# Decoder layer on eight cores: context keys projected earlier, two tiles transposed in a row, weight scaling and clipping reordered

## The chip, the cores and the metric

The kernel runs on the 8 cores of one Trainium2 chip. Every core runs the same program on its own 16 of 128 positions; no core waits for another. The metric is the device time in microseconds of the slowest core; lower is better. Engines are named as in the profile: PE (TensorE matmul), PEld (its weight loads), DVE (VectorE), ACT (ScalarE), POOL (GpSimd), SP (SyncE, which issues most DMAs).

## The reference

One decoder layer on x of shape 16 x 128 x 128. What is computed, cut to the parts that matter:

```
x = x + attn(layernorm(x))          # fast-weight memory, 16 heads of 64, then w_o and a layer norm with gain and bias
x = x + cross(layernorm(x), ctx)    # 16 heads of 8, keys/values from ctx_1024, additive bias, mask, softmax, W_O
x = x + ffn(layernorm(x))           # gate, up, down: ternary weights, activations rounded to 8 bits

scale = 1.0 / clip(mean(abs(w)), 1e-5)
wq    = clip(round(w * scale), -1.0, 1.0) / scale      # the weights of the ffn
T     = einsum('bhqd,bhkd->bhqk', Q, K) / sqrt(8) + bias, masked
out   = einsum('bhqk,bhkd->bhqd', softmax(T), V)
```

In the cross attention each of the 16 steps attends over the 128 positions; the queries come from the new x (called x1), the keys and values from the context, which does not depend on x.

## The kernel before

Each core holds 256 tokens, as two tiles of 128 rows (`TILES` = 2). The program is written by hand, one instruction stream per engine, joined by semaphores; the order on each engine is the order of the lines. PSUM has eight banks, and a table (`bank_uses`, L61) says in which order the named uses take a bank; `take`, `filled`, `freed` and `drained` wait and signal by it.

The stages around the change:

- DVE solves the memory's recurrence by substitution in two halves and ends each with a transpose into `wt` (L1120). PE then weighs the values with it: `weigh(0)` and `weigh(1)` (L471, matmuls at L478). Ahead of this and between the two PE projects the context in four blocks: keys `context_keys(n)` (L428, matmuls L432) and values `context_values(n)` (L436, L440). ACT copies them out with `copy_keys(n)` (two copies, L691) and `copy_context_values(n)` (L697).
- PE broadcasts the sums of the absolute weights (`wmean`, L486) and the query mask (`mq`, L488). DVE's `mean_weights` makes the scale of the three ffn weights from them; ACT multiplies each (`scale_weights(k)`, L731, which also rounds by adding a large constant), DVE clips it (`clip_weights(k)`, L1173), ACT subtracts the constant and writes bf16 (`round_weights(k)`, L740).
- DVE, with POOL for the inverse standard deviations (L842), makes the new x and its normalised form `x1n` (L984), one tile after the other. PE transposes each tile (L501), ACT copies it to `x1T` (`turned_rows(j)`, L736), PE multiplies with the query weights (L506), DVE adds bias and mask (`queries(j)`, L1208).
- `place(u)` spreads the queries of one unit (two steps, `UT` = 2, eight units) over the heads into `Qx`, two operations: units 0, 1, 4, 5 on DVE (L1223), units 2, 3, 6, 7 on POOL (L906).
- For each unit: PE `scores(u)` (L532), DVE `largest(u)` (L1232), ACT `exps(u)` (four exponentials with sums, L763), DVE `invert_sums(u, n)` for each half (L1239), POOL divides each half (`divide_probs`, L895), PE transposes (`turn_probs(u)`, L546), ACT `copy_probs(u)` (L772), PE `weigh_values(u)` (L561), DVE `own_heads(u)`. POOL's order is `place(2)`, `place(3)`, divides of unit 0, divides of unit 1, `place(6)`, divides of unit 2, `place(7)`, divides of units 3 and on. The loop over i on DVE sets the order of these with `clip_weights(2)` and `place(4)`, `place(5)`.
- `keep_warm(n, bank)` (L359) issues n matmuls of a matrix of ones that nobody reads; an f32 matmul is two passes in the trace.

Of the kernel before, what the change touches and what calls it, by code (L numbers as in the profile page):

```python
# [21 lines left out]
P = 128  # L22
# [9 lines left out]
TILES = TOK // P  # L32
# [29 lines left out]
def bank_uses():  # L62

    uses = [(("xT", 0), 6), (("xT", 1), 7), (("beta",), 6)]
    uses += [(("v", 0), 7), (("v", 1), 6), (("vo", 0, 0), 0), (("vo", 0, 1), 1), (("v", 2), 7),
# [3 lines left out]
    number, table = {}, {}  # L69
    for use, bank in uses:  # L70
        number[bank] = number.get(bank, 0) + 1
        table[use] = (bank, number[bank])
    return table


def decoder_layer(nc, x, ctxT, fside, mask, mask_q, wqk, wv, wbeta, wo, ln_g, ln_b, xbo, xcols, xw,
                  fw, ident, lay, order, tri, out):
    USE = bank_uses()
    with ExitStack() as stack:
# [103 lines left out]
        ps = stack.enter_context(nc.psum_tensor("ps", [P, 8, 512], F32))  # L183
        p_qk = ps[:, 0:2, :]
        p_att = [ps[:, 6 + g, 0:D] for g in range(NG)]
        p_x1T, p_xq = ps[:, 3, 0:P], [ps[:, k, 0:2 * P].rearrange("p (a n) -> p a n", a=2) for k in (7, 6)]
        p_s = [ps[:, 4:6, 0:UT * NB], ps[:, 6:8, 0:UT * NB]]
        p_pt = ps[:, 0:2, :]
        p_pv = [ps[:, k, 0:UT * Q4 * B].rearrange("p (k h b) -> p k h b", k=UT, h=Q4) for k in (2, 3)]
# [146 lines left out]
        def _(pe):  # L336
# [19 lines left out]
            def keep_warm(n, k=4):  # L356

                for _ in range(n):
                    nc.tensor.matmul(ps[:, k, 0:P], ones[:, :], ones[:, :], start=True, stop=True)  # L359
# [68 lines left out]
            def context_keys(n):  # L428

                o = take(("xk", n))  # L430
                for k, q in enumerate(GROUP):
                    mm = nc.tensor.matmul(o[32 * k:32 * k + 32], xw_s[:, 1, 32 * q:32 * q + 32], ctx_s[:, 512 * n:512 * n + 512],  # L432
                                          start=True, stop=True)
                produced(mm, ("xk", n))
# [36 lines left out]
            def weigh(c):  # L471

                pe.wait_ge(wt_ready, c + 1)
                for g in range(NG):
                    for e in range(2):
                        for q in range(PC):
                            b = PC * g + q
                            mm = nc.tensor.matmul(p_att[g][32 * q:32 * q + 32],  # L478
                                                  wt[:, c, B * e + 2 * b:B * e + 2 * b + 2, :].rearrange("p b t -> p (b t)"),
                                                  VO[c][:, e, b, :], start=(c == 0 and e == 0), stop=(c == NC - 1 and e == 1))  # L480
                    if c == NC - 1:
                        mm.then_inc(att_full, 1)

            weigh(0)
            pe.wait_ge(wsum_ready, 3)
            produced(nc.tensor.matmul(take(("wmean",))[:, 0:3], ones[:, :], wsum[:, :], start=True, stop=True), ("wmean",))  # L486
            pe.wait_ge(mqf_ready, 1)
            produced(nc.tensor.matmul(take(("mq",))[:, 0:TOK], ones[0:1, :], mq_f[:, :], start=True, stop=True), ("mq",))  # L488
            context_keys(2)
            weigh(1)  # L490
            context_values(2)
            context_keys(3)
            context_values(3)
            drained(pe, ("wmean",))
            keep_warm(3 * WARM, 2)
            pe.wait_ge(mq_ready, 1)


            for j in range(TILES):
                pe.wait_ge(x1n_ready, j + 1)  # L500
                nc.tensor.transpose(p_x1T, x1n[:, j, :], id_s[:, :]).then_inc(x1T_full, 1)  # L501
                keep_warm(WARM, 2)
                pe.wait_ge(x1T_ready, j + 1)
                pe.wait_ge(wq_ready, 4)
                for a in range(2):
                    mm = nc.tensor.matmul(p_xq[j][:, a], wq_g[:, a, :], x1T[:, P * j:P * j + P], start=True, stop=True)  # L506
                mm.then_inc(xq_full, 1)
# [138 lines left out]
        def _(act):  # L646
# [41 lines left out]
            def copy_keys(n):  # L688
                filled(act, ("xk", n))
                for a in range(2):  # L690
                    last = nc.scalar.activation(Kx[a][:, 4 * n:4 * n + 4, :].rearrange("p t k -> p (t k)"),  # L691
                                                bank(("xk", n)), ACT.Identity, bias=xc_g[:, 1:2])
                freed(last, ("xk", n))

            def copy_context_values(n):
                filled(act, ("xv", n))
                freed(nc.scalar.activation(Vx[:, 4 * n:4 * n + 4, :].rearrange("p t f -> p (t f)"),  # L697
                                           bank(("xv", n)), ACT.Copy), ("xv", n))
# [23 lines left out]
                nc.scalar.activation(fw_b[:, k, :], fw_f[:, k, :], ACT.Abs, accum_out=wsum[:, k:k + 1]).then_inc(wsum_ready, 1)  # L722
            copy_keys(1)
            copy_context_values(1)
            act.wait_ge(ones_set, 1)
            nc.scalar.activation(bv[:, :], ones[:, :], ACT.Identity, scale=xc_s[:, 2:3]).then_inc(bv_ready, 1)
            filled(act, ("mq",))
# [2 lines left out]
            def scale_weights(k):  # L730
                nc.scalar.activation(fw_f[:, k, :], fw_f[:, k, :], ACT.Identity, bias=round_s[:, 0:1],  # L731
                                     scale=wsc[:, k:k + 1]).then_inc(fw_rounded, 1)

            def turned_rows(j):
                act.wait_ge(x1T_full, j + 1)
                nc.scalar.activation(x1T[:, P * j:P * j + P], p_x1T, ACT.Copy).then_inc(x1T_ready, 1)  # L736

            def round_weights(k):
                act.wait_ge(fw_clipped, k + 1)
                nc.scalar.activation(fw_b[:, k, :], fw_f[:, k, :], ACT.Copy, bias=-ROUND).then_inc(fw_ready, 1)  # L740

            copy_keys(2)
            act.wait_ge(wsc_ready, 1)
            act.wait_ge(wsum_ready, 3)
            act.wait_ge(const_set, CONSTS)
# [2 lines left out]
            scale_weights(1)  # L748
            copy_keys(3)
            copy_context_values(3)  # L750
            turned_rows(0)
            scale_weights(2)
            turned_rows(1)
            round_weights(0)
            round_weights(1)
# [203 lines left out]
        def _(dve):  # L959
# [210 lines left out]
            def clip_weights(k):  # L1170

                dve.wait_ge(fw_rounded, k + 1)
                nc.vector.tensor_scalar(fw_f[:, k, :], fw_f[:, k, :], ROUND + 1.0, ROUND - 1.0, ALU.min, ALU.max).then_inc(fw_clipped, 1)  # L1173
# [39 lines left out]
            clip_weights(0)  # L1213
            dve.wait_ge(q_bias_ready, 4)
            queries(0)
            clip_weights(1)
            queries(1)
            dve.wait_ge(qraw_ready, TILES)
            dve.wait_ge(q_sel_ready, 8)
# [1 line left out]
            def place(u):  # L1221
                for a in range(2):
                    nc.vector.tensor_tensor(*placing(a, UT * u, UT * u + UT), ALU.mult).then_inc(qx_dve, 1)  # L1223

            place(0)
            place(1)

            def largest(u):
# [90 lines left out]
                                               op0=ALU.mult, op1=ALU.add).then_inc(dn_added, 1)  # L1319

            for i in range(UNITS + 3):
                if 1 <= i <= UNITS:
                    invert_sums(i - 1, 0)
                if i < UNITS:
                    largest(i)
                if i == 1:
                    clip_weights(2)
                if i in (1, 2):
                    place(3 + i)
                if 1 <= i <= UNITS:  # L1330
                    invert_sums(i - 1, 1)
                if i == UNITS + 1:
                    quantise_rows(0)
                if i >= 3:
                    own_heads(i - 3)
                if i == UNITS - 1:
                    sum_stats(0)
                if i == UNITS:
                    largest_row(0)
# [84 lines left out]
```

## Time and profile before

| | us |
|---|---|
| median of 2 runs | 92.6 (92.09 to 93.11) |
| the profiled execution | 93.03 |
| its span, slowest core (core 3) | 91.2 |
| spans of its eight cores | 89.1 to 91.2 |

| engine, core 3 | busy us | share of span |
|---|---|---|
| PE | 76.3 | 84% |
| DVE | 67.0 | 73% |
| ACT | 58.9 | 65% |
| POOL | 32.0 | 35% |

A span runs from a core's first to its last instruction; the time of the execution has about 1.8 us more around it. Positions in the trace are microseconds from the start of the core's span. A row of a timeline merges like instructions that follow each other: start, length, engine, line, operation, output and inputs, count, and in brackets the idle time before it with what ended it.

### The profile page before, as it was taken

What the parts mean: (1) busy time and instruction counts of PE and PEld (TensorE: products, weight loads), DVE (VectorE), ACT (ScalarE), POOL (GpSimd) and SP (SyncE); (2) the same over time, 40 slices, a digit from 0 to 9 for tenths busy, and PEclk for the clock granted to TensorE, in tenths of its full rate; (3) what the DMA queues carried; (4) which work ended last, traced back from release to release, by engine and by line L of the source; (5) the groups of instructions that cost most, each with busy time, mean ns of one, the idle gap of its engine ahead of it and who ended that gap; (6) DMA issues with size and microseconds to landing.
All of it is one profiled execution on the core that took longest, in us unless ns stands there. A gap on an engine that the chain in (4) does not pass through costs nothing.

```text
span 91.2 us, 2768 instructions; the slowest of 8 cores (89.1 to 91.2 us)
## 1 busy us (share of the span) xinstructions
PE 76.3 (84%) x1012; PEld 56.8 (62%) x1012; DVE 67.0 (73%) x248; ACT 58.9 (65%) x178; POOL 32.0 (35%) x111
## 2 busy tenths in 40 slices
PE   5999988999979679987899987759978798866770
PEld 5998656889866544844645877546755674653630
DVE  0691255658999999999988859594577779678951
ACT  0502688777599457849969754498699994624440
POOL 3391018400580000000002520858958844447020
PEclk9999999999999999999999999995799999999999
DMA  1699335589820000000031030000000000000000
GB/s 46 141 189 275 151 92 164 117 335 200 294 100 0 7 0 0 7 0 7 0 90 40 0 92 34 0 0 7 0 0 0 7 0 4 7 0 0 0 29 29
DMA packets 3727, 5.62 MB, mean 62 GB/s; under 512 B 1353, under 2 KB 2554, under 8 KB 3586
## 3 DMA queue, kind: packets, MB, share of 16 engines
q1 hardware_dynamic: 3536, 5.37, 20.5%
q8 instruction: 8, 0.13, 0.6%
q10 hardware_dynamic: 178, 0.07, 0.3%
q14 instruction: 5, 0.04, 0.1%
HBM read 5.29 MB, written 0.16 MB: 60 GB/s over the span
## 4 chain that ended last, share of the span: by engine, by line
PE 38%; DVE 38%; ACT 13%; issue 6%; POOL 2%; DVEq 0%; ACTq 0%
PE ps L359 9%; PE ps L352 7%; ACT pb L763 6%; PE ps L546 4%; DVE pr_s L1101 4%; DVE yt L1110 4%; ACT feat L661 3%; PE ps L532 3%; DVE gh L1017 2%; PE ps L372 2%; PE ps L478 2%; PE ps L561 2%; DVE small L1068 2%; DVE KQ L1288 2%; DVE mx L1232 1%
## 5 line engine op out<-in xcount | busy, mean ns | idle before, releaser
L359 PE MATMUL ps<-ones 128*128 128x128 f32 x106 | 17.3, 317 | 1.0 <-DVE ones L987 1.0
L359 PEld LDWEIGHTS ps<-ones 128*128 128x128 f32 x106 | 16.0, 229 | 1.5 <-DVE ones L987 1.0
L763 ACT ACTIVATE pb<-ps,mx 128x128 f32<-128x128 f32 x32 | 11.4, 380 | 2.4 <-DVE mx L1232 2.3
L842 POOL TENSOR_TENSOR rstd<-mv,half 128x1 f32<-128x1 f32 x6 | 3.4, 565 | 25.9 <-DVE mv L977 25.9
L999 DVE SCALAR_TENSOR_TENSOR KQ<-feat 128x512 f32<-128x512 f32 x8 | 5.5, 692 | 7.5 <-ACT feat L661 7.5
L661 ACT ACTIVATE feat<-ps 128x512 f32<-128x512 f32 x16 | 8.4, 590 | 2.8 <-PE ps L352 2.8
L895 POOL TENSOR_TENSOR pb<-pb,rden 128x256 f32<-128x256 f32 x14 | 8.6, 620 | 2.9 <-DVE rden L1239 2.6
L352 PE MATMUL ps<-xT,wqk_s 128*128 128x256 f32 x32 | 8.5, 398 | 1.0 <-ACT feat L661 0.8
L372 PE MATMUL ps<-KQ 64*128 64x80 f32 x128 | 8.5, 277 | 0.5 <-issue 0.4
L372 PEld LDWEIGHTS ps<-KQ 64*128 64x128 f32 x128 | 7.7, 187 | 1.4 <-issue 1.1
L532 PE MATMUL ps<-Kx,Qx 64*64 64x128 f32 x128 | 5.8, 302 | 2.8 <-ACT pb L763 2.3
L352 PEld LDWEIGHTS ps<-xT,wqk_s 128*128 128x128 f32 x32 | 5.5, 189 | 3.1 <-ACT feat L661 1.5
L763 ACT ACTIVATION_READ_ACCUMULATOR pb<-ps,mx 128x1 f32 x32 | 7.0, 220 | 0.0
L422 PE MATMUL ps<-wo_s,VT 64*32 64x128 f32 x256 | 5.3, 274 | 1.9 <-issue 1.0
L532 PEld LDWEIGHTS ps<-Kx,Qx 64*64 64x64 f32 x128 | 3.9, 146 | 4.5 <-issue 2.3
L546 PE MATMUL ps<-id_s,pb 128*128 128x128 f32 x32 | 6.2, 312 | 0.5 <-POOL pb L895 0.4
L669 ACT ACTIVATE DG<-ps 32x128 f32<-32x128 f32 x24 | 6.3, 263 | 0.2
L422 PEld LDWEIGHTS ps<-wo_s,VT 64*32 64x32 f32 x256 | 3.7, 105 | 4.1 <-issue 4.0
L772 ACT ACTIVATE pt<-ps 128x512 f32<-128x512 f32 x8 | 4.8, 602 | 1.7 <-PE ps L546 1.7
L1239 DVE RECIPROCAL rden<-rs 128x2 f32<-128x2 f32 x16 | 2.5, 161 | 4.6 <-ACT pb L763 4.6
L691 ACT ACTIVATE Kx<-ps,xc_g 128x512 f32<-128x512 f32 x8 | 5.0, 683 | 1.1 <-PE ps L432 1.1
L1232 DVE TENSOR_REDUCE mx<-ps 128x4 f32<-128x512 f32 x8 | 5.5, 683 | 0.2 <-PE ps L532 0.2
(152 smaller groups left out, 161.4 us busy)
## 6 DMA issues: line engine op xcount, KB each, us to landing
ctx_s<-in_ctxT SPq DMA_DIRECT2D x1, 1024.0 KB, 9.0
fw_f<-in_fw SPq DMA_DIRECT2D x1, 768.0 KB, 6.5
wqk_s<-in_wqk SPq DMA_DIRECT2D x2, 256.0 KB, 5.5
wqk_s<-in_wqk SPq DMA_DIRECT2D x1, 512.0 KB, 7.5
wv_s<-in_wv SPq DMA_DIRECT2D x1, 512.0 KB, 7.9
wo_s<-in_wo SPq DMA_DIRECT2D x1, 512.0 KB, 3.6
Kx<-in_fside SPq DMA_DIRECT2D x8, 64.0 KB
xw_s<-in_xw SPq DMA_DIRECT2D x1, 256.0 KB, 9.2
```

Of the source, the lines that this page charges most:

```text
L352: mm = nc.tensor.matmul(p_qk[:, u % 2, TOK * a:TOK * a + TOK], wqk_s[:, u, a, :], xT[:, :], start=True, stop=True)
L359: nc.tensor.matmul(ps[:, k, 0:P], ones[:, :], ones[:, :], start=True, stop=True)
L372: mm = nc.tensor.matmul(o[:, e, k, :], KQ[r, c, b, 0:PC].rearrange("p u a t -> p (u a t)"), KQ[r, c, b, :, 1, :], start=True, stop=True)
L422: mm = nc.tensor.matmul(o[e][32 * u:32 * u + 32, D * b:D * b + D], VT[r, PC * c + u, m:m + 2 * T], wo_s[r, PC * c + u, :], start=True, sto ...
L532: mm = nc.tensor.matmul(o[to:to + 64, a, NB * k:NB * k + NB], Qx[a][r, t].rearrange("p h b -> p (h b)"), Kx[a][r, t, :], start=True, stop= ...
L546: mm = nc.tensor.transpose(p_pt[:, u % 2, P * i:P * i + P], pb[:, u % 2, i, :], id_s[:, :])
L661: nc.scalar.activation(dst[:, u % 2, :].rearrange("p (b a t) -> p a b t", a=2, t=T), src, function).then_inc(done, 1)
L669: last = nc.scalar.activation(*gram_rows(n, k), ACT.Copy)
L763: last = nc.scalar.activation(pb[:, u % 2, i, :], p_s[u % 2][:, i // 2, P * (i % 2):P * (i % 2) + P], ACT.Exp, bias=mx[:, u % 2, i:i + 1], ...
L895: nc.gpsimd.tensor_tensor(pb[:, u % 2, i], pb[:, u % 2, i], rden[:, u % 2, i].unsqueeze(2).broadcast_to([P, 2, NB]), ALU.mult).then_inc(pn ...
L999: nc.vector.scalar_tensor_tensor(out=KQ[:, u // PC, :, u % PC].rearrange("p b a t -> p b (a t)"), in0=ex[:, u % 2, :].rearrange("p (b n) - ...
L1232: nc.vector.tensor_reduce(mx[:, u % 2, :].rearrange("p (e t) -> p e t", e=2), p_s[u % 2].rearrange("p e (t k) -> p e t k", k=NB), AX_X, AL ...
```

## The change

PE: `context_keys(2)` runs ahead of `weigh(0)` and no longer between the query mask's broadcast and `weigh(1)`. Ten warm matmuls instead of six stand before the transposes of `x1n`. Both tiles are transposed one behind the other, into two banks, and the query matmuls follow in a second loop; the two warm matmuls behind each transpose are gone.

ACT: `copy_keys(2)` moves ahead of the copies of `bv` and `mq`; `scale_weights(2)` moves from between the two `turned_rows` to ahead of them.

DVE: `clip_weights(1)` moves from between `queries(0)` and `queries(1)` to between `place(0)` and `place(1)`. In the loop over units `largest(1)` stands ahead of `invert_sums(0, 0)`; the other units keep their order.

The core of the diff:

```diff
-             (("xv", 0), 4), (("vo", 3, 0), 2), (("vo", 3, 1), 3), (("xk", 1), 5), (("xv", 1), 0), (("wmean",), 2), (("mq",), 3),
-             (("xk", 2), 1), (("xv", 2), 4), (("xk", 3), 5), (("xv", 3), 0)]
+             (("xv", 0), 4), (("vo", 3, 0), 2), (("vo", 3, 1), 3), (("xk", 1), 5), (("xv", 1), 0), (("xk", 2), 1), (("wmean",), 2), (("mq",), 3),
+             (("xv", 2), 4), (("xk", 3), 5), (("xv", 3), 0)]
...
-        p_x1T, p_xq = ps[:, 3, 0:P], [ps[:, k, 0:2 * P].rearrange("p (a n) -> p a n", a=2) for k in (7, 6)]
+        p_x1T, p_xq = [ps[:, k, 0:P] for k in (3, 2)], [ps[:, k, 0:2 * P].rearrange("p (a n) -> p a n", a=2) for k in (7, 6)]
...
+            context_keys(2)
             weigh(0)
...
-            context_keys(2)
             weigh(1)
...
-            keep_warm(3 * WARM, 2)
+            keep_warm(5 * WARM, 2)
             pe.wait_ge(mq_ready, 1)
 
 
             for j in range(TILES):
                 pe.wait_ge(x1n_ready, j + 1)
-                nc.tensor.transpose(p_x1T, x1n[:, j, :], id_s[:, :]).then_inc(x1T_full, 1)
-                keep_warm(WARM, 2)
+                nc.tensor.transpose(p_x1T[j], x1n[:, j, :], id_s[:, :]).then_inc(x1T_full, 1)
+            for j in range(TILES):
                 pe.wait_ge(x1T_ready, j + 1)
                 pe.wait_ge(wq_ready, 4)
...
             copy_context_values(1)
+            copy_keys(2)
             act.wait_ge(ones_set, 1)
...
-            copy_keys(2)
             act.wait_ge(wsc_ready, 1)
...
+            scale_weights(2)
             turned_rows(0)
-            scale_weights(2)
             turned_rows(1)
...
             queries(0)
-            clip_weights(1)
             queries(1)
...
             place(0)
+            clip_weights(1)
             place(1)
...
             for i in range(UNITS + 3):
+                if i == 1:
+                    largest(i)
                 if 1 <= i <= UNITS:
                     invert_sums(i - 1, 0)
-                if i < UNITS:
+                if i < UNITS and i != 1:
                     largest(i)
```

## Rows read from the trace of the kernel before

**Rows 1.** Spans and mean granted TensorE clock: the slowest core and core 7
```profile
core 3: 91.2 us, clock 0.981
...
core 7: 90.4 us, clock 1.000
```

**Rows 2.** The page: granted clock in 40 slices (tenths), and the chain by engine
```profile
PEclk9999999999999999999999999995799999999999
...
PE 38%; DVE 38%; ACT 13%; issue 6%; POOL 2%; DVEq 0%; ACTq 0%
```

**Rows 3.** Timeline of PE, core 3, 42 to 60 us
```profile
43.76 1.08 PE L478 MATMUL ps<-VO,wt 128*32 128x128 f32 x32 [0.93 <-DVE wt L1120]
...
45.71 1.07 PE L432 MATMUL ps<-ctx_s,xw_s 128*32 128x512 f32 x8
46.80 1.08 PE L478 MATMUL ps<-wqk_s,wt 128*32 128x128 f32 x32
...
50.89 1.50 PE L359 MATMUL ps<-ones 128*128 128x128 f32 x12
52.87 0.30 PE L501 MATMUL ps<-id_s,x1n 128*128 128x128 f32 x1 [0.48 <-DVE x1n L984]
...
54.09 0.27 PE L501 MATMUL ps<-id_s,x1n 128*128 128x128 f32 x1
...
54.73 0.71 PE L506 MATMUL ps<-x1T,wq_g 128*128 128x128 f32 x4
...
56.82 1.22 PE L532 MATMUL ps<-Kx,Qx 64*64 64x128 f32 x32 [0.48 <-DVE Qx L1223]
...
59.93 0.67 PE L532 MATMUL ps<-Kx,Qx 64*64 64x128 f32 x16 [1.25 <-ACT pb L763]
```

**Rows 4.** Timeline of DVE, core 3, 45 to 62 us
```profile
45.69 1.05 DVE L1120 STREAM_TRANSPOSE wt<-wf 128x512 f32<-128x512 f32 x1
...
53.16 0.35 DVE L984 TENSOR_SCALAR x1n<-xs,mv,rstd 128x128 f32<-128x128 f32 x1 [0.43 <-POOL rstd L842]
...
54.87 0.42 DVE L1173 TENSOR_SCALAR fw_f<-fw_f 128x512 f32<-128x512 f32 x1
55.48 0.61 DVE L1208 SCALAR_TENSOR_TENSOR qraw<-ps,q_bias,mq 128x128 f32<-128x128 f32 x2 [0.19 <-PE ps L506]
56.12 1.19 DVE L1223 TENSOR_TENSOR Qx<-qraw,q_sel 128x128 f32<-128x128 f32 x4
57.55 0.69 DVE L1232 TENSOR_REDUCE mx<-ps 128x4 f32<-128x512 f32 x1 [0.24 <-PE ps L532]
...
59.20 0.67 DVE L1232 TENSOR_REDUCE mx<-ps 128x4 f32<-128x512 f32 x1
...
60.75 0.21 DVE L1239 RECIPROCAL rden<-rs 128x2 f32<-128x2 f32 x2
...
61.47 0.95 DVE L1223 TENSOR_TENSOR Qx<-qraw,q_sel 128x128 f32<-128x128 f32 x2
```

**Rows 5.** Timeline of ACT, core 3: first turned tile, scaling of weights 2, first probabilities
```profile
53.21 0.28 ACT L736 ACTIVATE x1T<-ps 128x128 f32<-128x128 f32 x1 [1.27 <-PE ps L501]
53.39 0.80 ACT L731 ACTIVATE fw_f<-fw_f,round_s,wsc 128x512 f32<-128x512 f32 x1
...
62.33 0.60 ACT L772 ACTIVATE pt<-ps 128x512 f32<-128x512 f32 x1 [0.40 <-PE ps L546]
```

**Rows 6.** Timeline of POOL, core 3: first queries placed, second divide
```profile
57.48 1.94 POOL L906 TENSOR_TENSOR Qx<-qraw,q_sel 128x128 f32<-128x128 f32 x4 [4.36 <-DVE Qx L1223]
...
60.98 1.28 POOL L895 TENSOR_TENSOR pb<-pb,rden 128x256 f32<-128x256 f32 x2 [0.99 <-DVE rden L1239]
```

**Rows 7.** Timeline of POOL, core 7: first and last of five in a row
```profile
62.68 0.61 POOL L895 TENSOR_TENSOR pb<-pb,rden 128x256 f32<-128x256 f32 x1 [0.31 <-DVE rden L1239]
...
66.28 2.63 POOL L895 TENSOR_TENSOR pb<-pb,rden 128x256 f32<-128x256 f32 x4
```

More of the change, by code:

```diff
@@ L735, in turned_rows @@
                 act.wait_ge(x1T_full, j + 1)
-                nc.scalar.activation(x1T[:, P * j:P * j + P], p_x1T, ACT.Copy).then_inc(x1T_ready, 1)
+                nc.scalar.activation(x1T[:, P * j:P * j + P], p_x1T[j], ACT.Copy).then_inc(x1T_ready, 1)
             def round_weights(k):
```

## The prediction

> **What bounds the kernel now.** I read the spans of all cores first. The slowest core (3) spans 91.2 us at a mean granted clock of 0.981, core 7 spans 90.4 at 1.000 [rows 1]. The clock row of the page says where core 3 lost it: two of 40 slices of 2.28 us, from about 61.6 us on, at 0.5 and 0.7, that is TensorE at 1.2 GHz for a while, everything else at 2.4 [rows 2]. The chain that ended last is then shared by PE and DVE at 38% each with ACT at 13%: no engine is the bound everywhere, so each edit has to be priced by what waits for it. The change touches 42 to 62 us, and I read the timelines of PE, DVE, ACT and POOL there.
>
> The reader should see four stretches. (a) Up to 46.74 DVE's substitution sets the pace: its last transpose `wt` starts at 45.69 and takes 1.05, and `weigh(1)` starts on PE at 46.80; PE itself had come free just then, `context_keys(2)` having run from 45.71 for 1.07 [rows 3, 4]. (b) Then DVE and POOL normalise until the second `x1n` ends at 53.16 + 0.35 = 53.51 [rows 4]. (c) From there a relay: transpose, copy on ACT, query matmuls, `queries` on DVE, `place`, scores, `largest`. (d) From 58.3 ACT's exponentials, with POOL dividing the probabilities: each engine nearly full.
>
> **Context keys 2 ahead of the first weighing.** PE stands idle for 0.93 us before `weigh(0)` at 43.76 [rows 3]; eight matmuls of `context_keys(2)` take 1.07, so `weigh(0)` is pushed by about 0.15. What follows it (the two small broadcasts) is needed by DVE only at 46.77, so that is covered, with about 0.8 us to spare. The place that `context_keys(2)` leaves becomes idle: `weigh(1)` then waits for `wt` alone, whose end is 46.74. Today it starts 0.06 after that end; `weigh(0)`, which really waited, started 0.15 after the end of its own transpose. So the move buys between 0 and minus 0.09; I take **+0.05 us** (a small loss). Without its cover it would cost 1.07. On ACT the copy of these keys moves ahead as well, in front of items that waited for PE; the first weight scaling may start earlier, but the item behind it waits for PE's next values, so nothing comes of it. SP's second batch of side rows waits for keys 3 as before, whose copy moves by the same 0.05.
>
> **Transposes in a row, ten warm matmuls instead of six.** Today the first transpose of `x1n` starts at 52.87 after 0.48 us of idle, and the second only at 54.09, behind four warm passes and the first queries, though its `x1n` was ready at 53.51: it is 0.58 late [rows 3, 4]. The warm matmuls (two passes each, 12 passes in 1.50, so 0.11 from start to start) started at 50.89; 20 passes keep PE until about 50.89 + 0.05 + 20 x 0.11 = 53.15. The first transpose is thus 0.3 later than today, the second starts at 53.51 + 0.14 = 53.65. From a transpose to its query matmuls today takes 54.73 - 54.09 = 0.64, and from these to `queries(1)` 55.48 - 54.73 = 0.75. First tile: 53.15 + 0.64 = 53.79. Second: 53.65 + 0.64 = 54.29, but the first tile's four passes (0.71, of which the last 0.15 overlap what follows) hold PE until about 54.35; 54.35 + 0.75 = 55.10. `queries(0)` starts at about 53.79 + 0.75 = 54.54 and lasts 0.61, so `queries(1)` starts at about 55.15 to 55.2 where it started at 55.48: **-0.3 us** (between -0.1, if the warm matmuls run longer than their spacing says, and -0.35). The scaling of weights 2 (0.80) leaves the relay: it goes into the 1.27 us in which ACT waited for the first transpose [rows 5]. It cost nothing where it was either, since the copy behind it still waited for PE.
>
> **Clip 1 behind `place(0)`.** It stood between the two `queries` with DVE waiting another 0.19 behind it [rows 4], so removing it there frees nothing by itself; with the second queries arriving earlier it would have begun to cost. Behind `place(0)` it costs in full: 0.41 between the two halves of `place`. The four `place` operations take 1.19 together. So `place(1)` ends at 55.8 + 0.59 + 0.41 + 0.6 = 57.4, as today (56.12 + 1.19 = 57.31). Scores 0 start 0.3 earlier, but they are needed by `largest(0)`, and DVE stands in `place(1)` until 57.4. Thus `largest(0)` moves from 57.55 to about 57.45, **-0.1 us**, and POOL's `place(2)`, which waits for `place(1)` (57.48 today [rows 6]), moves by nothing, perhaps +0.05. This is where most of the 0.3 goes.
>
> **`largest(1)` ahead of the first inversion.** Today it starts at 59.20, behind a reciprocal that waits for ACT's first exponentials, and ends at 59.87; it could start at 57.55 + 0.69 = 58.24, right behind `largest(0)`. Then ACT need not wait for it, and clip 2, `place(4)` and the second inversion, today in a row behind it until 60.75, follow sooner [rows 4]. The first inversion stays where it was (POOL is in `place(2)` and `place(3)` until 57.48 + 1.94 = 59.42 anyway [rows 6]). Clip 2 then starts near 59.05 and `place(4)` near 59.45, and the second inversion near 60.1 instead of 60.8; POOL's divide behind it (60.98 today [rows 6]) is 0.7 earlier, and `copy_probs(0)` on ACT, which waited 0.40 for it at 62.33 [rows 5], meets ACT free at about 61.6: up to -0.65 there. One row speaks against the whole of it. `place(5)`, beside POOL's divides, took 0.95 for two operations where `place(0)` and `place(1)`, with POOL idle, took 0.60 for two [rows 4]; in the new order `place(4)` lies beside POOL's divide, so I add 0.3 to it: the second inversion is 0.4 earlier, not 0.7, and `place(5)` and the last inversion of unit 1, 0.2 to 0.4 earlier. The Trainium skill, SBUF — State Buffer, "Who interferes with whom", says that a VectorE instruction with two SBUF inputs contends with a GpSimd instruction that reads SBUF. By that rule the gain at the inversion would be 0.4, without it 0.7.
>
> **Where that gain ends.** In the undisturbed core 7 POOL works without a pause from 62.68 to 66.28 + 2.63 = 68.91: divide, `place(6)`, two divides, `place(7)`, four divides [rows 7]. That queue starts with the last inversion of unit 1. So what arrives at unit 3 and after is the gain of that inversion, 0.2 to 0.4, whatever ACT gained before. I take **-0.3 us** for the stage, the 0.1 of the item before included. Both ends: nothing (POOL's start at `place(2)` rules and contention takes the rest) and -0.7 (ACT rules).
>
> **Sum.** The profiled execution took 93.03 us, its slowest core 91.2, 1.8 lie around it. With -0.3 it is 92.7. The median shown is 92.6 (92.09 and 93.11): the profiled one is like the slower of the two, and 90.4 + 1.8 = 92.2 is near the faster, which suggests that the fast one had no core at the lower clock. From the median: 92.6 - 0.3 = **92.3 us**.
>
> **Rivals.**
> 1. *The gain stops at POOL.* `place(2)` starts no earlier, and if contention delays it as well, everything from unit 2 on arrives as today. Time 92.6. For it: POOL is without a pause in rows 7. Against: POOL waited 0.99 before 60.98, so its queue isn't full there.
> 2. *The lower clock disappears.* Core 3 falls to 1.2 GHz after PE had 1.25 us idle before scores 2 and further gaps until 61.6 [rows 2, 3]; core 7, same program, same gaps, doesn't. The new order closes the gap before the transposed probabilities by 0.4 or more. If no core falls, the 0.8 between core 3 and core 7 is gone too in executions like the profiled one, half of that in a median of such mixtures: 92.3 - 0.4 to 92.3 - 0.8, so 91.5 to 91.9. The skill, TensorE: Matmul & The Clock Gate, "What's actually happening", says the monitor's window runs free of the kernel's start; by that, which cores fall is a matter of phase, as cores 3 and 7 look.
> 3. *The lower clock comes more often* (the other side). The change makes new gaps in PE: about 0.9 before `weigh(1)`, 0.1 to 0.4 around the transposes, where eight warm passes go away, and 0.35 to 0.45 between scores 0 and 1, in front of the old 1.25. If that drops the clock on a core that keeps it today, or earlier, while the relay still hangs on PE, one more low stretch costs about 0.8 (rows 1): 92.3 + 0.8 = 93.1, slower than before. It decides once nearly every execution has such a core, since half of them seem to have one already.
> 4. *The warm matmuls overrun.* Bounded above: 0.3 of delay on the first transpose. It would need 0.6 to undo the second tile's gain, then 92.6 as in rival 1.
>
> **Chances.** Forecast (around 92.3) 0.45; rivals 1 and 4 together 0.2; rival 2 0.2; rival 3 0.12; the rest outside. The range reaches from the low end of rival 2 to rival 3: 91.4 to 93.1. A measurement of this kernel tells about 2% from no change; 2% is 1.85 us, below 90.75 or above 94.45, and no case reaches either. Faster by over 2%: 0.07; within: 0.9; slower: 0.03.
>
> **What the new profile would show.** Right: PE idle before `weigh(1)` for about 0.9 with `weigh(1)` still 0.1 to 0.15 after `wt`; the second transpose 0.14 after the second `x1n`; `queries(1)` 0.3 earlier relative to `wt`, `largest(0)` only 0.1 earlier; the second inversion 0.4 or more earlier; POOL without a pause afterwards, `copy_probs(3)` some 0.3 earlier. Wrong: `largest(0)` earlier by 0.3 (clip 1 hidden), a granted clock of 1.0 on all cores, or one under 1.0 before 58 us.

## The result: slower, 94.3 us against a forecast of 92.3

| | us |
|---|---|
| kernel after, median of 11 runs | 94.31 (93.69 to 94.6) |
| kernel before, median of the 10 runs of the same comparison | 94.04 (92.09 to 95.46) |
| ratio after to before | 1.0193 (95%: 1.0142 to 1.0244) |
| profiled execution after, and its span (core 5) | 94.11, 92.3 |

In some runs, whatever the kernel, cores of a die are slower at a lower clock (five of the ten of before, 94.78 to 95.46; the other five have a median of 92.44), and every ratio, range and count below leaves such runs out. The ratio says 1.4% to 2.4% slower, so the sign is sure, while it stays open whether the change costs more or less than 2%.

The spans and granted clocks of the cores come first, as before. Two of the eight cores are shown.

```profile
core 1: 88.3 us, clock 1.000
...
core 5: 92.3 us, clock 0.962
```

Core 1 is faster than every core of before (89.1 at best), and it is the only one at full clock: the other seven lie between 0.958 and 0.962 and span 90.2 to 92.3. Two rows of the page of core 5 answer to [rows 2], the granted clock in 40 slices and the chain by engine.

```profile
PEclk9999999999999999999985999999999999999579
...
PE 39%; DVE 34%; ACT 14%; issue 9%; POOL 2%; DVEq 0%; ACTq 0%
```

The low slices of before were one place, at about 62 to 66 us. Now there are two others: slices 21 and 22 (46 to 51 us), and 38 and 39 (85 to 90 us). The windows of 2 us of core 5 show them (the second ends in the window 88 to 90, at 0.84); the columns are busy us of PE, PEld, DVE, ACT and POOL with the number of instructions in brackets, then the granted clock, the DMA share and GB/s.

```profile
46.00:48.00 2.00, 1.27 (x33) 1.07 (x34) 1.63 (x7) 1.43 (x4) 0.00 (x0) 0.92 0.28 88
48.00:50.00 2.00, 2.00 (x12) 1.72 (x16) 1.76 (x9) 0.15 (x1) 0.54 (x1) 0.50 0.10 25
50.00:52.00 2.00, 2.00 (x13) 0.62 (x6) 1.83 (x8) 1.62 (x3) 1.19 (x2) 0.73 0.00 0
...
84.00:86.00 2.00, 1.50 (x10) 1.02 (x10) 1.75 (x4) 1.46 (x4) 0.41 (x3) 0.81 0.00 0
86.00:88.00 2.00, 2.00 (x11) 2.00 (x11) 1.57 (x5) 0.60 (x1) 0.48 (x2) 0.50 0.00 0
```

A granted clock of 0.50 is 1.2 GHz. What ran in it is in the timeline of PE, core 5, answering to [rows 3].

```profile
43.60 1.08 PE L478 MATMUL ps<-VO,wt 128*32 128x128 f32 x32 [0.24 <-DVE wt L1120]
...
46.73 1.08 PE L478 MATMUL ps<-wqk_s,wt 128*32 128x128 f32 x32 [1.10 <-DVE wt L1120]
47.74 2.07 PE L440 MATMUL ps<-xw_s,ctx_s 128*128 128x128 f32 x8
49.74 1.71 PE L432 MATMUL ps<-ctx_s,xw_s 128*32 128x512 f32 x8
51.38 1.16 PE L440 MATMUL ps<-xw_s,ctx_s 128*128 128x128 f32 x8
52.38 2.40 PE L359 MATMUL ps<-ones 128*128 128x128 f32 x20
54.61 0.38 PE L501 MATMUL ps<-id_s,x1n 128*128 128x128 f32 x2
```

And the same of core 1, whose clock stayed at 1.000:

```profile
45.21 1.08 PE L478 MATMUL ps<-wqk_s,wt 128*32 128x128 f32 x32 [1.10 <-DVE wt L1120]
46.22 1.16 PE L440 MATMUL ps<-xw_s,ctx_s 128*128 128x128 f32 x8
47.31 1.06 PE L432 MATMUL ps<-ctx_s,xw_s 128*32 128x512 f32 x8
48.30 1.16 PE L440 MATMUL ps<-xw_s,ctx_s 128*128 128x128 f32 x8
49.30 2.40 PE L359 MATMUL ps<-ones 128*128 128x128 f32 x20
51.53 0.27 PE L501 MATMUL ps<-id_s,x1n 128*128 128x128 f32 x1
51.97 0.33 PE L501 MATMUL ps<-id_s,x1n 128*128 128x128 f32 x1 [0.16 <-DVE x1n L984]
```

The gap that the moved keys leave is there, 1.10 us, on both cores, and both start `weigh(1)` 0.06 after the end of `wt`. On core 5 the next eight passes of values then take 2.07 instead of 1.16 and the eight of keys 1.71 instead of 1.06: 0.91 + 0.65 = **1.56 us** later. The third block of values is at full clock again, but the delay stays, since twenty warm passes stand behind it. The second tile's `x1n` was ready at 53.44; its transpose waits until after 54.61. On four other cores (0, 2, 3 and 6) the clock falls as `weigh(1)` begins or just before, so that `weigh(1)` itself takes 1.91 to 1.94 instead of 1.08; on all seven `place(0)`, below, comes out within 0.12.

DVE shows where the delay arrives. Its rows of core 5, first `wt`, then the two halves of `place` around clip 1 (answering to [rows 4]; L1222 was L1223):

```profile
45.63 1.04 DVE L1120 STREAM_TRANSPOSE wt<-wf 128x512 f32<-128x512 f32 x1
...
57.22 0.64 DVE L1222 TENSOR_TENSOR Qx<-qraw,q_sel 128x128 f32<-128x128 f32 x2
57.77 0.42 DVE L1173 TENSOR_SCALAR fw_f<-fw_f 128x512 f32<-128x512 f32 x1
58.11 0.64 DVE L1222 TENSOR_TENSOR Qx<-qraw,q_sel 128x128 f32<-128x128 f32 x2
58.67 0.68 DVE L1232 TENSOR_REDUCE mx<-ps 128x4 f32<-128x512 f32 x1
```

To set kernels side by side I count from the end of the second `wt` (45.63 + 1.04 = 46.67 here). `place(0)` starts at 57.22 - 46.67 = +10.55, where it was +9.38 before (56.12 - 46.74). The table gives such distances in us, each from the start of the first such instruction; "end" is the span's end.

| | place(0) | largest(0) | copy_probs(0) | copy_probs(7) | end |
|---|---|---|---|---|---|
| before, core 7, no low stretch | +9.38 | +10.81 | +15.38 | +28.56 | +43.55 |
| before, core 3, low at 60 to 66 | +9.38 | +10.81 | +15.59 | +29.48 | +44.46 |
| after, core 1, no low stretch | +8.98 | +10.44 | +14.92 | +28.09 | +43.15 |
| after, core 5, low twice | +10.55 | +12.00 | +16.48 | +29.65 | +45.63 |

In one trace the change is thus two things at once. Core 1 against core 7: the new order **gains 0.40**. Core 5 against core 1: the first low stretch **costs 1.57** at `place(0)`, which is carried whole to `copy_probs(7)` (1.56), and the second low stretch costs 45.63 - 43.15 - 1.56 = **0.92** more. The profiled executions close with this: 92.3 - 91.2 = 1.1 in the slowest core's span, 94.11 - 93.03 = 1.08 in their times.

The second stretch is at the tail. PE of core 5, then of core 1:

```profile
82.61 0.33 PE L584 MATMUL ps<-id_s,yq 128*128 128x128 f32 x1 [1.23 <-DVE yq L1282]
...
85.24 0.67 PE L612 MATMUL ps<-fw_b,hT 128*128 128x128 bf16 x4 [0.50 <-ACT hT L791]
85.71 2.87 PE L359 MATMUL ps<-ones 128*128 128x128 f32 x12
```

```profile
79.54 0.33 PE L584 MATMUL ps<-id_s,yq 128*128 128x128 f32 x1 [1.23 <-DVE yq L1282]
...
82.17 0.56 PE L612 MATMUL ps<-fw_b,hT 128*128 128x128 bf16 x4 [0.49 <-ACT hT L791]
82.56 1.56 PE L359 MATMUL ps<-ones 128*128 128x128 f32 x12
```

It follows a gap of 1.23 us that both cores have and that before had too. The twelve warm passes at 1.2 GHz take 1.3 us more, and what the kernel still needs stands behind them.

### The profile page after: what moved, and what is told of

It is laid out like the page before. It is cut to its first block, busy times and chain, and to the rows that moved or that the text cites. A ratio compares the mean times of both kernels' runs of the same rounds, so it can differ in the third digit from the quotient of the medians.

```text
span 92.3 us, 2768 instructions; the slowest of 8 cores (88.3 to 92.3 us)
## 1 busy us (share of the span) xinstructions
PE 77.4 (84%) x1012; PEld 57.9 (63%) x1012; DVE 67.6 (73%) x248; ACT 58.7 (64%) x178; POOL 31.8 (34%) x111
## 4 chain that ended last, share of the span: by engine, by line
PE 39%; DVE 34%; ACT 14%; issue 9%; POOL 2%; DVEq 0%; ACTq 0%
PE ps L359 12%; PE ps L352 7%; ACT pb L763 6%; DVE yt L1110 4%; DVE pr_s L1101 4%; PE ps L440 3%; ACT feat L661 3%; DVE gh L1017 2%; PE ps L546 2%; DVE Qx L1222 2%; DVE wt L1120 2%; PE ps L372 2%; PE ps L432 2%; DVE small L1068 2%; PE ps L532 1%
## 5 line engine op out<-in xcount | busy, mean ns | idle before, releaser
L359 PE MATMUL ps<-ones 128*128 128x128 f32 x106 | 18.1, 331 | 1.0 <-DVE ones L987 1.0
L359 PEld LDWEIGHTS ps<-ones 128*128 128x128 f32 x106 | 17.0, 243 | 1.5 <-DVE ones L987 1.0
L532 PE MATMUL ps<-Kx,Qx 64*64 64x128 f32 x128 | 5.3, 281 | 3.1 <-ACT pb L763 2.2
L440 PEld LDWEIGHTS ps<-xw_s,ctx_s 128*128 128x128 f32 x32 | 4.7, 225 | 2.7 <-issue 2.7
L906 POOL TENSOR_TENSOR Qx<-qraw,q_sel 128x128 f32<-128x128 f32 x8 | 4.1, 546 | 5.9 <-DVE Qx L1222 5.9
L546 PE MATMUL ps<-id_s,pb 128*128 128x128 f32 x32 | 5.6, 287 | 0.4 <-POOL pb L895 0.3
```

Of the source, the lines that this page charges most:

```text
L440: mm = nc.tensor.matmul(o[:, P * k:P * k + P], ctx_s[:, 512 * n + P * k:512 * n + P * k + P], xw_s[:, 2, :], start=True, stop=True)
L532: mm = nc.tensor.matmul(o[to:to + 64, a, NB * k:NB * k + NB], Qx[a][r, t].rearrange("p h b -> p (h b)"), Kx[a][r, t, :], start=True, stop= ...
L546: mm = nc.tensor.transpose(p_pt[:, u % 2, P * i:P * i + P], pb[:, u % 2, i, :], id_s[:, :])
```

## The experiments

The gap theory (G in the expectations): the idle stretch ahead of `weigh(1)` brings the clock down, and all of the loss follows from that; the rest of the change is a gain. Its rivals: the loss is in the order itself (W: the ten warm matmuls and the transposes in a row; V: clip 1 or `largest(1)` in the way on DVE), or the keys' place matters for another reason than the clock. Two letters more, O and C, stand for the gain of the rest: by O it comes from the order itself, by C from a clock that no longer falls. Besides ratios I count low stretches: by the windows, a core with one has a mean granted clock of about 0.98, with two about 0.96, so the mean clock of a core tells how many it had, though not where. Not counted is a fall in the last 2 or 3 us of the span, which most cores show in every kernel: it comes when PE has no matmul left (in the filled kernel below, core 0: last matmul until 87.38, granted clock 0.61 in 88 to 90) and leaves a mean of 0.992 or more.

**Keys 2 back in their old place, all else as after.** Their copy on ACT and their entry in the bank table go back too.

```diff
-            context_keys(2)
             weigh(0)
...
+            context_keys(2)
             weigh(1)
```

> The changed kernel with context keys 2 put back behind the query mask's broadcast (PE, ACT and the bank table as before); all other edits stay. Theory G (the gap): PE's 1.10 us of idle before the second weighing, which the move made, drops the clock to 1.2 GHz between 46 and 52 us; with the gap gone the granted clock is 1.0 there, the low stretch near the end goes too or not (open), and the time is 0.2 to 0.5 under the kernel before: ratio 0.994 to 0.998. Theory W (ten warm matmuls and the transposes in a row are too much for PE): nothing changes, ratio 1.015 to 1.02. Theory V (the new order on DVE costs): the same, 1.015 to 1.02.

Measured: 0.9849 of before (0.9778 to 0.9919), runs 91.58 to 92.67, faster than any of the theories said (0.994 to 0.998 by G). Of 56 core executions 48 had no low stretch and 8 had one; after had none on 3 of 96, one on 15 and two on 78. In the profile no core is low at 46 to 51 us, `place(0)` is at +8.98 or +8.99 on all eight, and the end at +43.1 but for cores 5 to 7, low at 82 to 86, at +43.8 to +44.1. So one moved group of matmuls turns a gain of some 1.5% into a loss of some 1.9%.

**Only the keys' move on the kernel before.**

> The kernel before with only the move of context keys 2 (PE, ACT, bank table). Theory G: the same idle of 1.1 us before the second weighing and the same low clock at 46 to 52 us on most cores, ratio 1.005 to 1.015: less than the whole change, since only six warm matmuls stand behind the late context values. Theories W and V: ratio 0.995 to 1.005, clock as before.

Measured: 1.0099 (1.0053 to 1.0144), slower, as expected by G. Low stretches: none on 3 core executions, one on 19, two on 50. PE of core 0:

```profile
47.00 1.08 PE L478 MATMUL ps<-wqk_s,wt 128*32 128x128 f32 x32 [1.11 <-DVE wt L1120]
48.01 2.08 PE L440 MATMUL ps<-xw_s,ctx_s 128*128 128x128 f32 x8
50.02 1.75 PE L432 MATMUL ps<-ctx_s,xw_s 128*32 128x512 f32 x8
```

The same picture without anything else of the change. But `place(0)` is at +10.25 to +10.31, at most 0.93 later than before, not 1.57: with six warm matmuls in front of the transposes there was slack (0.48 us in [rows 3]) that took up part of the 1.56.

**After, with four warm matmuls in the gap.** They read and write nothing that matters; the bank's last reader, a copy on ACT, is waited for.

```diff
+            drained(pe, ("xv", 0))
+            keep_warm(4, 4)
             weigh(1)
```

> The changed kernel with four warm matmuls (eight passes, 0.89 us) in the idle time ahead of the second weighing; nothing else differs. Theory G: granted clock 1.0 from 44 to 55 us on every core, ratio to the kernel before 0.99 to 0.998. Theories W and V: ratio 1.015 to 1.02. If the place of the keys mattered for another reason than the clock, this kernel stays slow and e1 is fast.

Measured: 0.9868 (0.9807 to 0.9929), a little under the expected 0.99 to 0.998, all runs at 91.7 to 91.83. Of 32 core executions 30 had no low stretch. PE of core 3:

```profile
45.66 1.16 PE L359 MATMUL ps<-ones 128*128 128x128 f32 x8
46.84 1.08 PE L478 MATMUL ps<-wqk_s,wt 128*32 128x128 f32 x32
47.85 1.16 PE L440 MATMUL ps<-xw_s,ctx_s 128*128 128x128 f32 x8
48.94 1.07 PE L432 MATMUL ps<-ctx_s,xw_s 128*32 128x512 f32 x8
```

The keys stay moved, the gap is gone, and so is the loss; its distances are those of the experiment with the keys back (+8.98, end +43.1). The place of the keys as such is worth nothing that these distances show; the gap is the cause. This is the run that tells the two apart.

**After, with six warm matmuls instead of ten.**

```diff
-            keep_warm(5 * WARM, 2)
+            keep_warm(3 * WARM, 2)
```

> The changed kernel with six warm matmuls ahead of the transposes instead of ten. Theory G: the low clock stays, but PE reaches the first transpose 8 passes (0.9 us) sooner where it is late, so ratio 1.005 to 1.012. Theory W: the loss is gone, ratio 0.995 to 1.0. Theory V: 1.015 to 1.02.

Measured: 1.0026 (0.9969 to 1.0082), no difference from before; 1.005 to 1.012 was expected. Low stretches: none on 8, one on 40, two on 32 of 80 core executions, so the first one still comes nearly always. One core of the profile, 5, had none; its wait ahead of `weigh(1)` was 0.80 where the other seven waited 1.09 to 1.11. Its `place(0)` is at +8.91. The others are at +9.61 to +9.70. The low stretch thus costs about 0.75 there with six and 1.57 with ten: half of the price was the four extra warm matmuls, issued behind late work. At full clock they cost 8.98 - 8.91 = 0.07. The profile also tells something of the second low stretch. Of the cores with a first one here and with the keys' move alone, the nine that ended `wt` by 46.31 us have the second too, and the six that ended it at 46.47 or later don't.

**Three parts alone on the kernel before.** The relay alone (ten warm matmuls, transposes in a row, scaling 2 ahead of both):

> The kernel before with only the relay's edits: both transposes in a row, ten warm matmuls ahead of them, scaling of weights 2 ahead. The first test left ratio 0.985 for all edits but the keys. Theory O (the order itself gives it): the relay brings queries(1) 0.3 us forward, clip 1 still lies between the queries and now costs up to 0.4, so the ratio is 0.997 to 1.003 and half of the cores still fall to 1.2 GHz once. Theory C (most of the 0.985 is the clock): the same if the relay doesn't touch the gap of 1.25 us ahead of scores 2; the shares of cores without a low stretch tell, half as before. If the relay is what keeps the clock up, nearly all cores stay at 1.0 and the ratio is 0.99.

One of its four runs is left (92.76), so there is no ratio. In its profile (95.05) cores 0, 2, 4, 6 and 7 had no low stretch: `place(0)` at +9.31 or +9.32, end at +43.49 to +43.56, where the five such cores of before are at +9.37 or +9.38 and +43.55 to +43.63. That is a gain of 0.06 at both.

DVE's part alone (clip 1 between the two `place`, `largest(1)` ahead):

> The kernel before with only the order on DVE: clip 1 between the halves of place, largest(1) ahead of the first inversion. Theory O: ratio 0.993 to 0.998, half of the cores still fall. Theory C: the gap ahead of scores 2 shrinks from 1.25 to 0.92 us, most cores keep 2.4 GHz from 58 to 66 us, ratio 0.985 to 0.992.

0.9892 (0.9863 to 0.9922); `place(0)` +9.38, `largest(0)` +10.84, `copy_probs(0)` +15.32, end +43.46 to +43.54 on cores without a low stretch: 0.05 to 0.1 at the end.

`largest(1)` ahead alone:

```diff
+                if i == 1:
+                    largest(i)
                 if 1 <= i <= UNITS:
                     invert_sums(i - 1, 0)
-                if i < UNITS:
+                if i < UNITS and i != 1:
                     largest(i)
```

> The kernel before with only largest(1) ahead of the first inversion. Theory O: ratio 0.994 to 0.998; by my sum in the prediction this edit alone gives 0.2 to 0.4 us of the 0.3 forecast. Theory C: PE's gap ahead of scores 2 stays near 1.25 less 0.1, so if the clock hangs on that gap, the share of cores that fall stays at half and the ratio is 0.995 or more; if it hangs on the later gap (before the second pair of transposed probabilities), which this edit closes, most cores stay up and the ratio is 0.985 to 0.99.

0.9871 (0.9842 to 0.9900); second inversion +13.79 (0.22 earlier than before), `copy_probs(0)` +15.16, end +43.37: 0.2 at full clock. Both ratios say more than 0.05 and 0.2 of 92.6 (0.1% and 0.2%). The profiles show one reason: none of their 16 cores is low at 60 to 66 us any more, where three of the eight of before were.

Relay and DVE's part together give 0.40 to 0.43 at full clock, more than the two by themselves (0.06, and 0.05 to 0.1). The relay alone brings the second query matmuls early to a DVE that is still in clip 1; DVE's part alone takes the clip away from there, and DVE then waits 0.52 instead of 0.19 for these matmuls. So neither moves `place(0)` by more than 0.06, and both together move it by 0.40. Clip 1 between the two `place` costs 0.03 at `largest(0)`. It costs more behind it: POOL's `place(2)` starts at +11.09 instead of +10.74, `place(4)` on DVE, now beside it, takes 1.23 instead of 0.98, and the second inversion is at +13.95 instead of +13.79 (DVE's part against `largest(1)` alone, core 1 of both).

**The kernel before with its own gap filled** (four more warm matmuls ahead of scores 2):

```diff
-                    keep_warm(3 - i, 2)
+                    keep_warm(6 if i == 1 else 1, 2)
```

> The kernel before with four more warm matmuls (eight passes, 0.89 us) in the gap of 1.25 us ahead of scores 2; no work is moved. Theory C: no core falls to 1.2 GHz between 58 and 66 us any more, the time is 0.4 to 0.8 us under the kernel before, ratio 0.991 to 0.996: the price of that low stretch by itself, averaged over runs. Theory O: ratio 1.0. If the warm matmuls hold up scores 2, ratio over 1.0.

0.9908 (0.9872 to 0.9944), on two runs (92.07 and 92.4), at the edge of the expected 0.991 to 0.996. PE of core 5 of the profile (94.25) waits 0.36 ahead of scores 2 where it waited 1.25:

```profile
57.62 1.60 PE L359 MATMUL ps<-ones 128*128 128x128 f32 x12
59.59 0.67 PE L532 MATMUL ps<-Kx,Qx 64*64 64x128 f32 x16 [0.36 <-ACT pb L763]
```

No core is low at 60 to 66. But `largest(1)` alone got rid of the same stretch with the wait still at 1.25 (its core 4, below), and closed only the smaller one behind it, ahead of the turned probabilities, to 0.20. So it is not this one gap by itself that decides: with 0.2 less idle time behind it the stretch was gone as well.

```profile
58.39 0.67 PE L532 MATMUL ps<-Kx,Qx 64*64 64x128 f32 x16 [1.25 <-ACT pb L763]
...
59.89 0.44 PE L546 MATMUL ps<-id_s,pb 128*128 128x128 f32 x2 [0.20 <-POOL pb L895]
```

**The tail's gap filled too.** Fourteen warm matmuls instead of ten before the last `turn_rows(1)`, on top of the filled kernel and of the one with the keys back:

```diff
-            keep_warm(5 * WARM)
+            keep_warm(7 * WARM)
             turn_rows(1)
```

> The changed kernel with the gap ahead of the second weighing filled as in e3, and fourteen warm matmuls instead of ten in the ffn, ahead of the second tile's transpose, where PE stood idle for 1.23 us. If the low stretch at 82 to 86 us comes from that gap, no core has one any more and the time is at or below e3's, ratio to the kernel before 0.98 to 0.987; if it doesn't, some cores still have it and the time is e3's within 0.3%. If the four overrun the transpose, 0.2 us later than e3.

> Context keys 2 back in their place (as e1) and fourteen warm matmuls in the ffn. e1 had the late low stretch on 8 of 56 cores in undisturbed runs, each 0.8 us longer. Filled: none, ratio 0.978 to 0.985, best of all kernels here together with e9. If it is not from that gap: as e1, 0.985.

0.9896 (0.9860 to 0.9933), runs 91.59 to 91.89, and 0.9863 (0.9798 to 0.9928), three runs, 91.07 to 91.65; both ratios are just above the expected ones (0.98 to 0.987, 0.978 to 0.985). No low stretch on any of 56 and 24 core executions. PE of core 1 of the second kernel, where it waited 1.23 (the first row shows the last 22 of the 28 warm passes):

```profile
77.75 2.62 PE L359 MATMUL ps<-ones 128*128 128x128 f32 x22
80.71 0.33 PE L584 MATMUL ps<-id_s,yq 128*128 128x128 f32 x1 [0.34 <-DVE yq L1282]
```

By their medians (91.69 and 91.36) these are the fastest kernels here, and they beat both before and after. Against the same kernels without the tail's warm matmuls (0.9868 and 0.9849, measured beside other runs of before) the intervals overlap: what the runs do show is that low stretches no longer occur.

**How much filling is enough: two warm matmuls instead of four.**

> The changed kernel with two warm matmuls (four passes, 0.44 us) ahead of the second weighing, so that some 0.65 us stay idle. The changed kernel itself is at 1.019 with 1.10 us idle, the filled one at 0.987. If any idle there is enough: near 1.01 to 1.02 and low stretches at 46 to 50 us on most cores. If it goes by how much is idle: few cores or none, 0.985 to 0.995.

0.9908 (0.9867 to 0.9948), as expected if it goes by how much is idle, runs 91.61 to 92.35; 58 of 64 core executions had no low stretch. PE of core 5:

```profile
45.74 0.71 PE L359 MATMUL ps<-ones 128*128 128x128 f32 x4
46.91 1.08 PE L478 MATMUL ps<-wqk_s,wt 128*32 128x128 f32 x32 [0.46 <-DVE wt L1122]
```

With a wait of 0.46 nearly every core keeps its clock, with one of 1.10 nearly every one loses it.

**The kernel before with `largest(1)` ahead and the tail filled.** It is the smallest change here with hardly a low stretch, and so the yardstick for the rest of the order.

> The kernel before with largest(1) ahead of the first inversion and fourteen warm matmuls in the ffn. e7 (without the latter) had 0.987 with one low stretch on 7 of 24 cores. If relay and clip 1 give something beside largest(1), e10 is faster than this one, by 0.1 to 0.3 us; if they give nothing, the two are equal. Ratio 0.983 to 0.988.

0.9949 (0.9912 to 0.9987), median 92.09: slower than the expected 0.983 to 0.988. That range was set by the 0.9871 of `largest(1)` alone, measured beside other runs of before. The two kernels are nearly the same and their medians too (91.98 and 92.09), yet their ratios differ by 0.8% and the intervals don't meet. So the intervals are too narrow for comparing ratios of different series, and small gains below 1% are better read from distances in the traces. The 3% between after and the kernels without its gap is far beyond this.

75 of 80 core executions had no low stretch, against 121 of 232 of before. The stretch at 60 to 66 can have come at most five times in 80, where the profile of before has it on three of eight cores. In the same series as this kernel, the one with the keys back and the same tail has 0.9863 and the filled one 0.9896, with medians of 91.36 and 91.69. Four of the ten runs here (92.52 to 92.6) had a core with a low stretch; against the other six (median 91.98) relay and clip bring 0.3 to 0.6 us. The intervals of the three ratios just overlap, so this rests on the distances in the traces, which differ by some 0.25 at the end (+43.07 to +43.21 against +43.32 to +43.45).

## Why the prediction was wrong

**The step that failed** is the sentence "The place that `context_keys(2)` leaves becomes idle", followed by **"+0.05 us"**. The gap was seen and its length was right (about 0.9 forecast, 1.10 measured), but it was priced as time in which nothing is late. Its price was the clock: 1.56 us at once, and 0.92 at the tail. As matmuls alone the term was even smaller than forecast: `weigh(1)` starts 0.06 after `wt` as before, so 0.00.

**Rival 3 had the mechanism, with a chance of 0.12 and a price of 0.8.** It named this gap first and said that it decides once nearly every execution has such a core. Three things were missed in it.
- *The chance.* The rows at hand were a gap of 1.25 us, behind which core 3 lost its clock and core 7 did not [rows 3, 1], and a gap of 0.9 was taken for a weaker cause than that. In fact 93 of 96 core executions had at least one low stretch. The kernel is timed by its slowest core, so even a gap that costs one core in eight its clock is paid in most executions.
- *The price.* 0.8 came from core 3 against core 7, a stretch in which ACT and POOL cover a part of PE's delay. At 47 us PE's work is not covered: the next things in its queue, and ten warm matmuls behind them, all stand in front of the first transpose. With six it was 0.75, with ten 1.57. My price was taken from another place's cover. The "ten warm matmuls instead of six" were priced at 0.3 on a PE that is on time, and never on one that is late.
- *That a second low stretch goes with the first.* Before had at most one on 230 of 232 core executions; after had two on 78 of 96, though the tail's gap of 1.23 is unchanged. The filled kernel, with that same tail, had one stretch on 2 of 32. So it was the first stretch, or its delay of 1.56, that made the second likely. By what way, the runs don't show. It also came on cores without a first one (cores 5 to 7 of the kernel with the keys back), and where the delay was 0.75 to 0.93 it went with how early the core was. No run fills the tail's gap while the first one stays open.

**Rival 2, the lower clock disappears,** was right where I placed it. No core of after is low at 60 to 66; `largest(1)` ahead alone does it. It would have been the result, had the keys stayed: the kernel with them back has a median of 91.78, inside the 91.5 to 91.9 of that rival. Rivals 2 and 3 were not exclusive, and I had treated them as if they were.

The terms of the sum, read from core 1 against core 7:
- *Relay, -0.3:* -0.40 at `place(0)`. The transposes went as forecast (the second 0.05 after its `x1n`, not 0.14), and the warm matmuls ran until 0.39 after the first `x1n`.
- *Clip 1 eats it, `largest(0)` only -0.1:* wrong, -0.37. The two `place` and the clip cost less than was summed. DVE's rows of core 1:

```profile
54.13 0.64 DVE L1222 TENSOR_TENSOR Qx<-qraw,q_sel 128x128 f32<-128x128 f32 x2
54.70 0.42 DVE L1173 TENSOR_SCALAR fw_f<-fw_f 128x512 f32<-128x512 f32 x1
55.03 0.65 DVE L1222 TENSOR_TENSOR Qx<-qraw,q_sel 128x128 f32<-128x128 f32 x2
55.59 0.68 DVE L1232 TENSOR_REDUCE mx<-ps 128x4 f32<-128x512 f32 x1
...
57.55 1.23 DVE L1222 TENSOR_TENSOR Qx<-qraw,q_sel 128x128 f32<-128x128 f32 x2
58.70 0.21 DVE L1239 RECIPROCAL rden<-rs 128x2 f32<-128x2 f32 x2
```

  From `place(0)` to `largest(0)` it is 55.59 - 54.13 = 1.46, against 57.55 - 56.12 = 1.43 before, in which 0.24 was a wait for PE, now filled by the clip. The prediction added durations (0.59 + 0.41 + 0.6 = 1.6) where neighbours in the rows overlap by 0.07 to 0.09. Its chain started 0.08 late as well (`place(0)` at -0.32 instead of -0.40), and 0.05 was left between its end and `largest(0)`: 0.14 + 0.08 + 0.05 is the 0.27 that it was off. It had listed exactly this as a sign of error ("`largest(0)` earlier by 0.3"), and also a clock under 1.0 before 58 us; both signs came.
- *`largest(1)` ahead:* the inversion at 58.70 is +13.55, where it was 60.75 - 46.74 = +14.01: -0.46, for 0.4 forecast. That is near for the wrong reason: 0.37 of it was there at `largest(0)` already, and `largest(1)` alone, on the kernel before, gave 0.22. `place(4)` took 1.23 for its two operations, for 0.9 forecast. It ran at 57.55 to 58.78 beside POOL's `place(3)` and first divide, where in the old order it met an idle POOL and took 0.64. The Trainium skill, SBUF — State Buffer, "Who interferes with whom", has two-input VectorE instructions contend with GpSimd's reads; the trace agrees, and DVE's pair cost twice its time.
- *Rivals 1 and 4:* neither came. The gain of 0.46 at the inversion and at `copy_probs(0)` is still 0.47 at `copy_probs(7)`, so it didn't stop at POOL, and the ten warm matmuls made the first transpose 0.25 later, for 0.3 forecast.
- *Sum, -0.3:* -0.40 at full clock. The size was about right, in part by luck, since two of its terms were off in opposite directions; but this was not what set the time.

The measured time lies above the range because the range's upper end was rival 3 at the price of one stretch, 0.8. With the measured 1.56 + 0.92 = 2.48 in its place the same sum gives 94.8, or 93.9 where the execution of before had a low stretch of its own to lose (0.9); 94.31 lies between.

## What to carry to other kernels

Moving a matmul group out of the wait between two dependent steps leaves a hole in PE, and the hole can have a price even if nothing is late in it: look at what runs right behind the hole, price it at half clock together with what is queued behind it, and let the slowest core decide. Where work must move, try a few warm matmuls in its place; but warm matmuls just ahead of critical transposes add to the price of a low stretch before them. Two rivals of opposite sign at different places of the kernel can both come true, so their times have to be added, not chosen between.

## What was not expected of the hardware

- With a wait of 1.10 us on PE between small matmuls the granted clock went from 1.00 to 0.50 for the next two or three groups of matmuls on seven of eight cores, while with one of 0.46 at the same place 58 of 64 core executions had no low stretch. The Trainium skill, TensorE: Matmul & The Clock Gate, "What's actually happening", says that activity is what releases the throttle; the trace agrees. But a wait's length alone does not tell the outcome: in the kernel with the keys back and the tail filled `weigh(0)` of core 3 waited 1.60, and in the filled kernel the last transpose of core 1 waited 1.24 as in after, and no low stretch came behind either; core 1 of after kept its clock behind the same 1.10. What the difference is stays open.
- Two warm matmuls (0.71 us) in the wait of 1.10 were nearly enough. With four, and the tail filled, the kernel also varies less: seven runs within 91.59 to 91.89, where the runs of before beside them spread over 92.14 to 93.4.
- At 1.2 GHz the eight f32 matmul passes of values went from 1.16 to 2.07 and 2.08 us and the twelve warm passes of the tail from 1.56 to 2.87, a factor of 1.8.
